# The residual's load moves within a batch's first unit in a two-attention kernel

**Profiler page.** One profiled execution on the slowest core, in us unless ns is written; L12 is line 12 of the kernel. 1 busy time (PEld: TensorE's weight loads), 2 busy tenths in 40 slices (PEclk: granted clock), 3 DMA queues, 4 the chain that ended last, 5 costly groups with the idle time before them and its releaser, 6 DMA issues.

```text
span 1428.4 us, 20468 instructions
## 1 busy us (share of the span) xinstructions
PE 1334.3 (93%) x7822; PEld 882.0 (62%) x7822; DVE 794.9 (56%) x981; ACT 671.3 (47%) x1213; POOL 654.0 (46%) x665
## 2 busy tenths in 40 slices
PE   4789999999999996999999999999999999999987
PEld 4566767777777764778888888764444344443433
DVE  5456666656676667242132321257777776767772
ACT  3234443444444345243223322227676766766664
POOL 3157565666657543251101004421856656646543
PEclk9989999999999999999999999999999999999999
DMA  5325343444434344321102013424447545564341
GB/s 190 102 63 135 87 125 91 107 108 111 125 83 126 88 120 133 133 89 38 51 1 89 1 37 112 63 53 80 107 90 141 109 85 135 98 128 91 63 106 61
DMA packets 71041, 134.00 MB, mean 94 GB/s; under 512 B 17672, under 2 KB 23168, under 8 KB 70944
## 3 DMA queue, kind: packets, MB, share of 16 engines
q1 hardware_dynamic: 62880, 123.15, 35.3%
q0 software_dynamic: 7776, 8.95, 2.3%
q10 hardware_dynamic: 288, 0.59, 0.2%
HBM read 56.11 MB, written 13.17 MB: 49 GB/s over the span
## 4 chain that ended last, share of the span: by engine, by line
PE 58%; DVE 14%; SPq 10%; DMA 8%; ACT 3%; issue 3%; POOL 3%; DVEq 0%; ACTq 0%; POOLq 0%
PE ps L25 13%; PE ps L26 12%; PE ps L27 12%; SPq L213 8%; PE ps L1124 7%; PE ps L1135 6%; DVE a_rsum L408 3%; DMA a_QKS<-a_srcC 3%; DVE a_mx L398 3%; DVE a_hT_lo L387 2%; PE ps L301 2%; PE ps L1105 1%; DMA a_QKS<-a_mrow 1%; ACT a_PT L1208 1%; DMA sums_rows<-a_O 1%
## 5 line engine op out<-in xcount | busy, mean ns | idle before, releaser
L1247 DVE TENSOR_REDUCE a_mx<-ps 128x2 f32<-128x1024 f32 x243 | 293.7, 1221 | 88.5 <-PE ps L1105 88.5
L1208 ACT ACTIVATE a_PT<-ps 128x512 f32<-128x512 f32 x512 | 272.7, 595 | 114.5 <-PE ps L1124 114.0
L1124 PE MATMUL ps<-a_QKS 49*128 49x512 f32 x512 | 199.7, 465 | 20.1 <-DMA a_QKS<-a_mrow 8.9
L398 DVE TENSOR_REDUCE a_mx<-ps 128x1 f32<-128x512 f32 x256 | 162.4, 683 | 95.5 <-PE ps L271 95.3
L1124 PEld LDWEIGHTS ps<-a_QKS 49*128 49x128 f32 x512 | 83.1, 190 | 182.5 <-ACT a_PT L1208 120.5
L1105 PE MATMUL ps<-a_QKS 48*128 48x512 f32 x486 | 189.1, 467 | 3.3 <-DVE a_mx L1247 2.8
L740 DVE TENSOR_TENSOR m_g_lo<-m_g,m_g_hi 128x512 fp32r<-128x512 f32 x64 | 47.4, 741 | 256.8 <-ACT m_g_hi L691 256.4
L359 ACT ACTIVATE a_PT<-ps 128x512 f32<-128x512 f32 x256 | 133.1, 610 | 71.7 <-PE ps L301 71.7
L458 POOL TENSOR_TENSOR a_PT<-a_PT 128x512 f32<-128x512 f32 x112 | 147.7, 1319 | 16.1 <-PE ps L315 16.1
L684 ACT ACTIVATE m_g<-ps,m_b_col 128x512 f32<-128x512 f32 x64 | 44.1, 689 | 234.1 <-PE ps L27 233.9
L1135 PE MATMUL ps<-a_PT,a_V 128*32 128x512 f32 x1024 | 141.1, 624 | 0.2 <-ACT a_PT L1208 0.2
(11 more groups left out here) (149 smaller groups left out, 2564.3 us busy)
## 6 DMA issues: line engine op xcount, KB each, us to landing
a_QKS<-a_srcM SPq DMA_DIRECT2D x128, 128.0 KB, 4.8
a_QKS<-a_srcA SPq DMA_DIRECT2D x126, 96.0 KB, 2.1
a_QKS<-a_srcB SPq DMA_DIRECT2D x126, 96.0 KB, 2.1
a_QKS<-a_srcC SPq DMA_DIRECT2D x126, 96.0 KB, 2.1
a_V<-hT SPq DMA_DIRECT2D x32, 256.0 KB, 3.8
m_stage<-w SPq DMA_DIRECT2D x16, 512.0 KB, 4.8
a_QKS<-a_srcA SPq DMA_DIRECT2D x64, 128.0 KB, 4.4
a_recips<-recips_rows POOLq DMA_DIRECT2D x30, 256.0 KB, 3.7
```

What stands on the lines that cost most here:

```text
L398: dve.tensor_reduce(mx[:, q, x:x + 1], psum[:, GEN[(n + q) % len(GEN)], :], AX_X, ALU.max).then_inc(gen_released, 1)
L1124: pe.matmul(psum[:, bank, :], QKS[rows, slot, pair, L + kt * P:L + (kt + 1) * P], QKS[rows, slot, pair, 0:L], start=True, stop=True).then_ ...
L1208: act.activation(PT[:, kt, 2 * a + pair, :], psum[:, c.piece % ST_BANKS, :], ACT.Exp, scale=SCALE).then_inc(ring_done, 1)
L1247: dve.tensor_reduce(mx[:, v % 2, q, pair:pair + 3:2], psum[:, bank:bank + 2, :], AX_X, ALU.max).then_inc(gen_released, 1)
```

**Timings so far.**

| | before |
|---|---|
| median of 3 runs | 1430.01 us |
| profiled execution | 1430.61 us, span 1428.4 us |
| TensorE (PE) busy | 1334.3 us, 93% |
| VectorE (DVE) busy | 794.9 us, 56% |
| ScalarE (ACT) busy | 671.3 us, 47% |
| GpSimd (POOL) busy | 654.0 us, 46% |
| chain that ended last | PE 58%, DVE 14%, SPq 10%, DMA 8% |

**Task.**

```python
x = _L0_xattn_ref(ctx_2048, x, mask, ...)        # attention, rmsnorm, MLP: (8, 256, 512)
# second attention: query = x, context = ctx_2048, 8 batches, 16 heads, D = 16
q = _conv1x1(Wq, query).reshape(B_, H, D, Lq)
k = _conv1x1(Wk, context).reshape(B_, H, D, Lq)
v = _conv1x1(Wv, context).reshape(B_, H, D, Lq)
attn = jax.nn.softmax(jnp.einsum('bhdi,bhdj->bhij', q, k) * D ** -0.5, axis=-1)
out = jnp.einsum('bhij,bhdj->bhdi', attn, v).reshape(B_, Cq, Lq)
return _conv1x1(Wo, out) + bo[None, :, None] + query      # query is the residual
```

**Modification.** The item RL leaves the head of a batch's first unit and is put at its fourteenth part (i == 13), after M, which is at the tenth. Nothing else changes; the last batch's RL in END stays.

```diff
@@ -943,8 +943,10 @@
         g, b = u % GROUPS, u // GROUPS
         before_this = u > 0
         even = u % 2 == 0
-        out = [("RL", b - 1, 0)] * (g == 0 and b > 0)
+        out = []
         for i in range(NST):
+            if i == 13 and g == 0:
+                out += [("RL", b - 1, 0)] * (b > 0)
             out += [("ST", u, i)]
             v, part = u + 1 + (i + AHEAD) // NST, (i + AHEAD) % NST
             if v < UNITS:
```

**Predicted.** TensorE was taken as close to always busy through the second attention, so only its waits count. 1430.0 - 6 (row of maxima) - 1 (sums' chain) = 1423; likeliest 1423.5 us, range 1419 to 1429.

**Effect.** New time over old: 0.9927, so faster.

The changed kernel took 1419.51 us (median of 15 runs, 1412.83 to 1427.64) against 1429.15 us before (15 runs, 1421.83 to 1438.37). The ratio is 0.9927, with a 95% interval of 0.9903 to 0.9951: some 10 us faster, with 7 to 14 us in the interval. The profiled execution took 1417.1 us.

A forecast was written before the change was run, and what follows sets the result against it.

The forecast's parts named there:

- The main cause: Second attention, once per batch: SyncE's wait at the residual load delays the row of maxima; TensorE waits 8.9 us.
- The row's size: TensorE's waits for the row of maxima in the second attention: most of 8.9 us gained, say 6 us.
- The account of what makes the row late: SyncE issues the row of maxima 1.03 us late, behind the ring loads; it shares DMA engines with residual and ring loads.
- The term for the second chain: Sums' store, load and VectorE's reciprocal ahead of maxima: store quicker without the residual load; about 1 us more gained.
- The collision of the sums' load with the bulk: Residual ahead of next inputs' loads delays sums' load some 2 us, maxima held back in six batches: 1435 us; slower 0.04.
- the sum, which priced a wait at its own length: Whole kernel: gains in TensorE's waits subtracted from the time, 1430.0 - 6 - 1 = 1423 us.

**Why the prediction had the way right and the size wrong.**

The forecast was 1423.5 us, 6.5 us less than before, as 6 us of waits for the row of maxima and 1 us from the chain through the sums of the exponentials. The ratio of the times came to 0.9927 (0.9903 to 0.9951), some 10 us less: 1419.51 us against 1429.15 us. In what follows the data waits are TensorE's waits for the row of maxima, for VectorE's maxima and for the ring loads.

- **The main cause is as forecast: TensorE no longer waits for the row of maxima.** Before, SyncE stood 29.4 us in seven waits at the residual's load, until the store of the same buffer had landed, and held the ring loads (the transfers that fill the tile `QKS`) and the row behind it. After, TensorE's waits for the row fell from 8.9 us to 0.4 us. Where the load stays at the head of the unit, and only a second buffer takes its wait away, those waits are 0.8 us and the kernel takes 1417.55 us. So the gain does not need the load to be later; with the load between the ring loads and the row it was 1417.85 us, with 0.5 us of waits for the row.
- **The row's size was put too low.** Most of the 8.9 us, "say 6 us", were to be gained; 8.5 us were.
- **The account of what makes the row late was incomplete.** It named 1.03 us of late issue and the shared DMA engines. With SyncE's wait put back alone, and the load still behind the row, SyncE was held 26.7 us, and yet the kernel took 1415.24 us. TensorE waited 3.4 us for the row and 4.0 us for ring loads, but not at all for maxima (in the slowest of the six runs, 1422.3 us). The row has slack: sent out 2.1 us late in the mean of seven batches, by a round trip to DRAM, it made TensorE wait in one. The old order sent it out only 1.3 us late in the mean, at most 2.4 us. It took more than the slack since there the row was also slow: in one batch it took 4.42 us to land, where it takes 1 us when SyncE lets it land before it issues anything behind it. The residual alone ahead of the row left 0.5 us of waits, the held ring loads alone 3.4 us, the two together 8.9 us. These figures point to the crowd of transfers, some 1.3 MB, that SyncE's wait pushed together ahead of the row; no run has that crowd without the wait.
- **The term for the second chain, 1 us more, had the wrong sign.** The chain itself (the sums' store, their load, VectorE's reciprocal) did come 1 us earlier, by its load and not, as forecast, by its store (the load was issued 5.1 us behind the store before, 5.3 us after): measured from the finished row, the reciprocal started 7.4 us later before and 6.4 us after, and VectorE's waits for the load fell from 19.4 to 12.9 us. But TensorE's waits for maxima behind the reciprocal rose from 3.8 to 5.3 us, those for ring loads from 0.5 to 2.0 us, 3 us together against 1 us of gain. A likely reason is that TensorE comes there sooner once it is not held at the row; this is not shown, and for the ring loads no run shows the cause. The collision of the sums' load with the bulk, named as the way to a slower kernel, was there before the change (5.55 us to land in one batch) and stayed (4.73 us). What it still cost shows in the kernel where SyncE lets the row land before it issues the bulk: waits for maxima 1.6 us, and 1411.66 us.
- **The step that failed is the sum, which priced a wait at its own length.** The data waits fell from 13.2 to 7.7 us, by 5.5 us, less than the 7 us forecast, and the time by more. The term left out is TensorE's clock: behind a wait of 1.6 us it was granted at half, 1.2 GHz, for some 7 us. In the profiled pair TensorE's busy time fell by 7.3 us beside the 5.5 us of waits, together 12.8 of the span's 13.5 us. With the row held back by three round trips to DRAM in each of seven batches the data waits were 16.8 us longer than with one, the busy time 9.3 us, and the time 20 us by the ratios: 1.2 us for each us of wait. Against the kernel with the bulk behind the row's landing it was 1.5 us. At these prices 5.5 us make 7 to 8 us, at the low end of the interval of 7 to 14 us.

The whole case in one table: TensorE's waits in the second attention by what it waited for and its busy time in the whole kernel, from each kernel's one profile, the time of that profiled execution, and the median time, all in us.

| kernel | row | maxima | ring loads | sum | busy | profiled | median |
|---|---|---|---|---|---|---|---|
| before | 8.9 | 3.8 | 0.5 | 13.2 | 1334.3 | 1430.61 | 1429.15 |
| changed | 0.4 | 5.3 | 2.0 | 7.7 | 1327.0 | 1417.1 | 1419.51 |
| load at the head, two buffers | 0.8 | 6.2 | 0.7 | 7.7 | 1322.6 | 1413.51 | 1417.55 |
| load before the row, behind the ring loads | 0.5 | 5.4 | 1.9 | 7.8 | 1331.1 | 1419.88 | 1417.85 |
| changed, wait alone at the head | 3.4 | 0.0 | 4.0 | 7.4 | 1333.2 | 1422.3 | 1415.24 |
| changed, bulk behind the row's landing | 0.9 | 1.6 | 1.0 | 3.5 | 1321.3 | 1408.42 | 1411.66 |
| changed, row later by one round trip | 1.3 | 0.0 | 1.5 | 2.8 | 1325.3 | 1410.58 | 1411.68 |
| changed, row later by three | 16.9 | 0.0 | 2.7 | 19.6 | 1334.6 | 1435.32 | 1436.6 |

In the main the time follows the sum of the waits and not any one of them. The busy time does so only roughly: at 7.4 to 7.8 us of waits it lies between 1322.6 and 1333.2 us, a spread wider than the 7.3 us between the kernel before and the changed one. Part of it lies before 950 us, in code that no change touches: there the eight profiles have some 18 to 37 us at half clock. So one pair of profiles does not settle how much of the 10 us is the clock's. The clocks of all runs say that it is less than in the profiled pair, where the mean granted clock went from 0.974 to 0.982: it was 0.976 in the mean of 31 executions of the kernel before and 0.979 in 15 of the changed one. An estimate from that: some 9 us less at half clock, at 0.3 us each 3 us of busy time, beside 5.5 us of waits. The clock also varies between executions of one kernel. In the changed kernel's runs it was 0.984 where it took 1412.83 us and 0.976 where it took 1427.64 us. The four kernels with 7.4 to 7.8 us of waits also differ by 4 us among themselves, which their intervals don't resolve.

**What to carry to other kernels.**

Look at what stands behind a waiting transfer in the issuing engine's order: a load that waits for its own buffer's store can be harmless itself and still hold a small transfer that other engines wait for, and crowd together what goes ahead of it. A second buffer and a later place cure it equally well. Then ask where the bulk goes instead, and let small transfers on a dependent chain leave first: one wait of SyncE for the row's landing, ahead of 1.5 MB, brought the kernel from 1419.51 us to 1411.66 us, ratios 0.9927 and 0.9861 to the kernel before. Where TensorE is the bound, price a wait of 1 to 3 us at 1.2 to 1.5 times its length, as measured here, if the granted clock falls behind it.

**What the runs showed of the hardware.**

- In a stretch where TensorE was busy nearly all the time, single waits of 1.2 to 3.0 us were followed by 4 to 7 us at half clock, but not each one: in the kernel before a wait of 1.2 us at about 1085 us had the clock at 1.00 behind it, and one of 1.2 us at about 1259 us was followed by half clock. In the kernel with seven waits of 1.7 to 3.0 us for the row all seven were. A wait of 0.9 us for maxima in the changed kernel, at about 1031 us, also had 7 us at half clock behind it.
- A small transfer beside bulk took longer. The load of the sums (16 KB, GpSimd's queue) took 4.73 us in the changed kernel, issued 0.39 us behind SyncE's residual load, and 5.55 us in the kernel before, among the loads of the next inputs; its median over all 15 in the changed kernel's profile was 2.6 us. The Trainium skill (DMA: Bandwidth & Descriptors, "Queues, rings and completion order") says that each DMA engine takes turns between the queues it has work for, a packet at a time. A small transfer that shares the engines with bulk in this way would take longer, and the 4.73 us agree with that.
- The same holds on one queue: the row took 4.42 us to land behind the residual and the six ring loads, and about 1 us where they had left earlier and nothing was issued behind it.
- The Trainium skill (DMA: Bandwidth & Descriptors, "Anatomy of one DMA — SWDGE (gpsimd) path") says that any wait for a semaphore happens on the issuing sequencer before dispatch, not on the DMA engines. SyncE's 29.4 us at the residual's load agree with that, and the ring loads and the row stood behind it.
- A transfer added to the path of the row did not make the kernel slower (1411.68 us, ratio 0.9896, against 0.9927 without it); it moved three larger ones by 2 us. That it made it faster is likely but not clear of the intervals.
